# The summing stage of a graph network kernel: six one-hots in one instruction, two matrices joined, a new order on VectorE

### What is the reference?

```python
def gcn_and_head(h6_all, edge_index, edge_weight, W, b, W1, b1, W2, b2):
    row, col = edge_index                         # 100000 edges and one self-loop per node
    norm = dinv[row_sl] * ew_sl * dinv[col_sl]
    xw = h6_all @ W
    msgs = xw[col_sl] * norm[:, None]
    h7 = jax.ops.segment_sum(msgs, row_sl, num_segments=N) + b
    h = jax.nn.relu(h7 @ W1 + b1)
    return h @ W2 + b2
...
x = x + gcn_and_head(_layernorm(x), ...)
logits = _layernorm(x) @ router_w.T               # 8 experts
rw, re = jax.lax.top_k(softmax(logits), 2)        # gates, and the place of each row in its expert's list
```

### Which lines change?

- The six one-hots of a group are made by one VectorE instruction, which compares six broadcast receiver numbers with a broadcast counter row; it waits until all six tiles' earlier one-hots are used, and signals six at its end.
- Both later groups of a block (1 and 2) are made ahead of the routing's maximum; group 2 stood between the maximum and the gates.
- The head's first two matrices are multiplied once, at the end of the first stage (four transposes and four products on TensorE, copies on ScalarE, and the bias b carried through W1). The middle layer of the head is gone, on TensorE and on ScalarE.
- On TensorE the head's output comes after tile 8 instead of 11, the logits after 6 instead of 5, the ranks after 12 instead of 13.
- On VectorE the next block's group 0 is made ahead of the routing's places.

```diff
+            act.wait_ge(w_turned, 1)
+            nc.scalar.activation(turned_w.rearrange("p i m n -> p (i m n)"), PB[3][:, :], ACT.Copy).then_inc(w_turned_out, 1)
+            act.wait_ge(w_joined, 1)
+            nc.scalar.activation(GW[:, 0:512], PB[4][:, :], ACT.Copy)
+            for o in range(2):
+                nc.scalar.activation(KC[:, K_B1 + o:K_B1 + o + 1], PB[7][:, o:o + 1], ACT.Identity,
+                                     bias=KC[:, K_B1 + o:K_B1 + o + 1])
             phase_end(act)
...
                 if head is not None:
-                    head_layer(head, mid_mm, mid_t, 3, ACT.Identity, K_B, mid_made)
+                    head_layer(head, hid0_mm, hid_t, 2, ACT.Relu, K_B1, hid0_made)
                 if route is not None:
                     route_probs(route)
-                if head is not None:
-                    head_layer(head, hid0_mm, hid_t, 2, ACT.Relu, K_B1, hid0_made)
...
             def one_hots0(b, n, dmas, k):
                 dve.wait_ge(row_in[k], dmas + 16)
-                for u in range(UG * k, UG * (k + 1)):
-                    dve.wait_ge(row_used, n + u + 1)
-                    nc.vector.tensor_scalar(oneh_w[:, u, :], iota, back[:, u, D:D + 1], C[:, ds(b + C_NEG, 1)],
-                                            ALU.subtract, ALU.is_equal).then_inc(oh_made, 1)
+                dve.wait_ge(row_used, n + UG * (k + 1))
+                group = slice(UG * k, UG * (k + 1))
+                nc.vector.scalar_tensor_tensor(
+                    oneh_w[:, group, :], back[:, group, D:D + 1].broadcast_to([P, UG, P]), C[:, ds(b + C_NEG, 1)],
+                    iota.unsqueeze(1).broadcast_to([P, UG, P]), ALU.add, ALU.is_equal).then_inc(oh_made, UG)
...
                     one_hots0(b, n, dmas, 1)
+                    one_hots0(b, n, dmas, 2)
                 if route is not None:
                     route0_max(route)
-                if b is not None:
-                    one_hots0(b, n, dmas, 2)
-                if route is not None:
                     route0_gates(route)
                 if head is not None:
                     head_sum(head)
-                if route is not None:
-                    route0_places(route)
                 if b is not None:
                     more_rounds0(b, rounds, before)
                     if not last:
                         one_hots0(b + 1, dve.snap((before + rounds) * UW), dve.snap((before + rounds) * 16), 0)
+                if route is not None:
+                    route0_places(route)
...
+            pe.wait_ge(in_gw, 64)
+            pe.wait_ge(stats_made, 1)
+            for i in range(2):
+                for m in range(2):
+                    mm = pe.transpose(PB[3][:, (2 * i + m) * P:(2 * i + m + 1) * P], gw[0][:, i, m * P:(m + 1) * P], ident)
+            mm.then_inc(w_turned, 1)
...
+                    mm = pe.matmul(PB[4][:, i * D:(i + 1) * D], turned_w[:, i, m, :], gw[1][:, m, :], start=(m == 0),
+                                   stop=(m == 1))
+            mm.then_inc(w_joined, 1)
             phase_end(pe)
...
                     after[2] = [lambda: head_turn(head)]
-                    after[4] = [lambda: head_layer(head, agg_t_made, gw[0], agg_t, 3, mid_mm)]
-                    after[8] = [lambda: head_layer(head, mid_made, gw[1], mid_t, 2, hid0_mm)]
-                    after[11] = [lambda: head_out(head)]
+                    after[4] = [lambda: head_layer(head, agg_t_made, gw[0], agg_t, 2, hid0_mm)]
+                    after[8] = [lambda: head_out(head)]
                 if route is not None:
                     after[3] = [lambda: route_turn(route)]
-                    after[5] = [lambda: route_logits(route)]
-                    after[13] = [lambda: route_ranks(route)]
+                    after[6] = [lambda: route_logits(route)]
+                    after[12] = [lambda: route_ranks(route)]
```

More of the change, by code:

```diff
@@ L131, in build @@
         ext = R3[0:B, 3900:3902]
+        turned_w = R3[:, 4960:5472].rearrange("p (i m n) -> p i m n", i=2, m=2)
         rowf = R3[0:1, 4000:4000 + 8 * BK].rearrange("p (a b) -> p a b", a=8)
@@ L144, in build @@
         agg_in = R1[:, 8192:8192 + D]
-        agg_t, mid_t, hid_t = (R1[:, 8448 + D * i:8448 + D * (i + 1)].rearrange("p (k n) -> p k n", k=2) for i in range(3))
+        agg_t, hid_t = (R1[:, 8448 + D * i:8448 + D * (i + 1)].rearrange("p (k n) -> p k n", k=2) for i in range(2))
         x_norm0 = R1[:, 9216:9216 + D]
@@ L297, in build @@
         in_w0, in_wr, in_w1, in_small = sem("in_w0"), sem("in_wr"), sem("in_w1"), sem("in_small")
-        agg_begun, agg_ready, agg_turned, agg_t_made, mid_mm, mid_made, hid0_mm, hid0_made, head_y, head_added = (
-            sem("agg_begun"), sem("agg_ready"), sem("agg_turned"), sem("agg_t_made"), sem("mid_mm"), sem("mid_made"),
-            sem("hid0_mm"), sem("hid0_made"), sem("head_y"), sem("head_added"))
+        agg_begun, agg_ready, agg_turned, agg_t_made, w_turned, w_turned_out, w_joined, hid0_mm, hid0_made, head_y, head_added = (
+            sem("agg_begun"), sem("agg_ready"), sem("agg_turned"), sem("agg_t_made"), sem("w_turned"),
+            sem("w_turned_out"), sem("w_joined"), sem("hid0_mm"), sem("hid0_made"), sem("head_y"), sem("head_added"))
         var_made, rstd_made, norm0_made, norm0_added, x_turn_mm, x_turn_moved = (
@@ L1353, in _ @@
         def _(pe):
+            gw = [GW[:, 512 * i:512 * (i + 1)].rearrange("p (k o) -> p k o", k=2) for i in range(4)]
             pe.wait_ge(in_const, 32)
@@ L1380, in _ @@
             pe.matmul(PB[1][:, 0:B], ones, tot, start=True, stop=True).then_inc(bases_ready, 1)
+            pe.wait_ge(in_gw, 64)
[4 more added lines that the diff above has]
+            mm.then_inc(w_turned, 1)
+            for o in range(2):
+                for m in range(2):
+                    pe.matmul(PB[7][:, o:o + 1], gw[1][:, m, o * P:(o + 1) * P], KC[:, K_B + m:K_B + m + 1], start=(m == 0),
+                              stop=(m == 1))
+            pe.wait_ge(w_turned_out, 1)
+            for i in range(2):
+                for m in range(2):
+                    mm = pe.matmul(PB[4][:, i * D:(i + 1) * D], turned_w[:, i, m, :], gw[1][:, m, :], start=(m == 0),
+                                   stop=(m == 1))
+            mm.then_inc(w_joined, 1)
             phase_end(pe)
@@ L1408, in layer @@
                 mm.then_inc(signal, 1)
-            pe.wait_ge(in_gw, 64)
             pe.wait_ge(in_small, 112)
-            gw = [GW[:, 512 * i:512 * (i + 1)].rearrange("p (k o) -> p k o", k=2) for i in range(4)]
             def sum_round(b, n, after):
```

### What does the profiler show before the change?

How to read it: one execution, slowest core, us unless ns; L and a number is a source line. 1 busy time by engine, 2 the same in 40 slices (tenths; PEclk the granted TensorE clock), 3 DMA queues, 4 the chain that set the end, 5 groups by cost and what they waited for, 6 DMA issues and landing times.

```text
span 4251.4 us, 91251 instructions
## 1 busy us (share of the span) xinstructions
PE 3420.7 (80%) x18583; PEld 2753.7 (65%) x18584; DVE 2163.5 (51%) x7883; ACT 1421.5 (33%) x4436; POOL 2194.1 (52%) x2604
## 2 busy tenths in 40 slices
PE   4366666566665788888887979997999999999999
PEld 3344444454544666666666944444899999999998
DVE  8844444444443455555563434544455555555554
ACT  5144444444443111111113521121333334444444
POOL 1077777777776222222223233333766666666663
PEclk9877777778777898999898989998999999999999
DMA  4044444444443655555543433444333333333332
GB/s 132 8 137 140 141 141 140 141 141 145 143 142 121 211 159 156 156 155 158 153 146 121 132 110 149 155 152 162 97 96 97 95 96 96 96 95 96 96 96 58
DMA packets 306177, 537.86 MB, mean 127 GB/s; under 512 B 48530, under 2 KB 234005, under 8 KB 299628
## 3 DMA queue, kind: packets, MB, share of 16 engines
q1 hardware_dynamic: 204220, 266.85, 20.2%
q0 software_dynamic: 101808, 269.67, 19.4%
HBM read 341.67 MB, written 208.24 MB: 129 GB/s over the span
## 4 chain that ended last, share of the span: by engine, by line
PE 57%; issue 13%; DMA 11%; DVE 9%; POOL 3%; DVEq 3%; POOLq 2%; ACT 1%; SPq 0%; ACTq 0%
PE PS L1641 13%; DMA msgs_sorted<-R,idx 9%; PE PS L1584 9%; PE PS L1419 7%; PE PS L1525 7%; PE PS L1625 6%; PE PS L1399 3%; PE PS L1557 2%; PE PS L1546 2%; POOL msgs_sorted L495 2%; PE PS L1435 2%; DVE R L830 1%; DVE R L971 1%; ACT R L647 1%; PE PS L1442 1%
## 5 line engine op out<-in xcount | busy, mean ns | idle before, releaser
L495 POOL DMA_INDIRECT msgs_sorted<-R,idx x882 | 880.1, 998 | 291.4 <-issue 170.0
L607 POOL DMA_INDIRECT R<-hx_rows,idx x882 | 843.7, 957 | 343.7 <-issue 211.3
L781 ACT ACTIVATE R<-PS,KC 128x128 f32<-128x128 f32 x1176 | 432.4, 368 | 670.4 <-PE PS L1641 607.8
L1419 PE MATMUL PS<-R 128*128 128x256 f32 x1764 | 510.9, 419 | 133.3 <-DVE R L971 133.3
L1641 PE MATMUL PS<-R 128*128 128x128 f32 (+1 forms) x4704 | 598.9, 277 | 0.0
L1399 PE MATMUL PS<-R 128*128 x1764 | 595.1, 506 | 2.6 <-DVE R L947 1.8
L1641 PEld LDWEIGHTS PS<-R 128*128 128x128 f32 x4704 | 567.7, 192 | 31.1 <-ACT R L781 16.3
L647 ACT ACTIVATE R<-PS,R 128x256 f32<-128x256 f32 x882 | 414.4, 473 | 388.2 <-PE PS L1399 386.2
L1399 PEld LDWEIGHTS PS<-R 128*128 128x128 f32 x1764 | 450.4, 264 | 94.2 <-issue 3.7
L1391 PE MATMUL PS<-R 128*128 128x49 bf16 x882 | 140.7, 212 | 446.5 <-DVE R L940 446.5
L1419 PEld LDWEIGHTS PS<-R 128*128 128x128 f32 x1764 | 329.1, 206 | 215.5 <-DVE R L971 168.5
(11 more groups left out here) (283 smaller groups left out, 4737.6 us busy)
## 6 DMA issues: line engine op xcount, KB each, us to landing
R<-msgs_sorted SPq DMA_DIRECT2D x147, 792.0 KB, 4.6
R<-in_dst_rows SPq DMA_DIRECT2D x294, 192.0 KB
hx_rows<-R SPq DMA_DIRECT2D x49, 1024.0 KB, 3.9
msgs_sorted<-R,idx POOLq DMA_INDIRECT x882, 2.5
R<-hx_rows,idx POOLq DMA_INDIRECT x882, 2.7
R<-routed_rows SPq DMA_DIRECT2D x105, 128.0 KB, 2.0
expert_rows<-R POOLq DMA_DIRECT2D x105, 128.0 KB, 2.0
X<-in_x SPq DMA_DIRECT2D x7, 896.0 KB, 10.6
```

The costliest lines, as they stand in the source:

```text
L495: pool.indirect_dma_start(msgs, bass.IndirectOffsetOnAxis(ap=slot_idx(half, u), axis=0), msg[:, half, u, :], None, bounds_check=last_row, ...
L607: pool.indirect_dma_start(rows_in[:, u, :], None, hx, bass.IndirectOffsetOnAxis(ap=idx[:, u:u + 1], axis=0),).then_inc(got[u], 16)
L781: nc.scalar.activation((H1, H2)[layer][:, e % 2, m, :], PB[3 + i % 3][:, 0:P], ACT.Relu, bias=KC[:, k0:k0 + 1]).then_inc(hid1_moved, 1)
L1419: pe.matmul(PS[:, ds(b % 2, 1), 0:D], oneh_w[:, u, :], back[:, u, 0:D], start=(u == 0), stop=(u == UW - 1)).then_inc(row_used, 1)
```

### What were the times without the change?

| what | us |
|---|---|
| median of 3 runs (4251.25 to 4263.59) | 4251.38 |
| the profiled execution's own time | 4253.08 |
| its span | 4251.4 |
| TensorE matmul busy in the span | 3420.7 |
| VectorE busy in the span | 2163.5 |
| TensorE's products of one-hot and messages (line 1419), busy | 510.9 |
| VectorE's one-hots (line 971), busy | 258.1 |
| one 256-wide fused multiply and add on VectorE (line 979), in a step near the stage's end | 0.48 |
| a group's load from DRAM (line 422), median from issue to landing | 4.6 |

### What happened to the run time?

New time over old: 0.950, so faster.

The changed kernel takes 4041.33 us (median of 8 runs, 4040.11 to 4043.4) against 4251.78 us (median of 8 runs, 4246.27 to 4263.59): a ratio of 0.950, 95% interval 0.949 to 0.951. The whole gain lies in the summing stage. Between the first and the last of the head's transposes, 48 steps apart, there were 818.1 us before (1414.1 to 2232.2 us of the span); there are 602.4 us after.

A forecast was written before the change was run, and what follows sets the result against it. TensorE was taken as nearly always busy in plain steps, held up after jumps by VectorE's code loading. Savings of 152 us over 23 pairs and 5 in written-out steps, less 3 for joining, gave 4251 - 154, stated as 4095 us, range 4000 to 4165.

The forecast's parts named there:

- two idle gaps of VectorE after the jump: Summing stage, first step after the loop's jump back: VectorE idle 5.32 and 2.84 us, taken for loading of its code.
- if the first gap stays: Summing stage, step after the jump back: 5.32 us gap remains, second falls where TensorE has one-hots; 16 to 17 us.
- The likeliest case: First gap stays, second is hidden: step after the jump about 5 us less, 6.6 us a pair, 152 over 23 pairs.
- the step after the jump: Summing stage, first step after the loop of two jumps back: 21.99 us, forecast at 16 to 17.
- near 4000: Both VectorE gaps go with the shorter code: pairs save some 11 us, time near 4000 us.
- The loop's code is a good deal shorter: VectorE's summing loop: a group takes one instruction of about 1 us instead of six at 0.28.
- The plain step: Summing step not following a jump back, TensorE nearly always busy: 14.06 us, forecast 12.4, one head layer (1.25 us) less.
- The feared wait for group 2's load: Slower side: group 2's one-hots, now ahead of the routing, wait for a load taking 4.6 us after the block's last tile.
- the chain that was feared: VectorE's maximum, gates, sum and group 0 stretch each step by 1 us, gaps unchanged: 4300 us; chance of slower 0.04.
- Joining the matrices: End of the first stage, behind ScalarE's last rows: multiplying the head's matrices once adds about 3 us.

### Why the prediction held, and which step of it missed

The prediction was 4095 us, 4000 to 4165; the time is 4041.3 us, 210 us less than before where 156 were forecast.

**The main cause: code that was loaded anew at each jump back of VectorE's loop is no longer loaded.** The prediction named the two idle gaps of VectorE after the jump (5.32 and 2.84 us in one step) as the loading of code, because the second came in the middle of a group that one load brings. That held. Of the kernel's 135 instruction packets 23 are left, and with the old kernel's loop merely moved 36 instructions down its program, executing exactly what it did before, the kernel took 0.962 of the time (0.960 to 0.963). The other way round, the changed kernel with long code in a branch that is never taken took 0.949; with the loop moved by 234 instructions besides, it got 137 packets and a gap back (5.60 us in one step) and took 0.978. In the stage, the loading is 159.5 of the 215.7 us gained (818.1 us before, 658.6 with the loop moved, 602.4 after).

**The step that missed: "if the first gap stays".** The likeliest case had the first gap stay and the second hidden, 5 us gained in the step after the jump and 6.6 us in a pair of steps. But of the first gap only 1.64 us stayed, where the program reads the block's entry from its table, and of the second nothing. The step after the jump gained 7.3 us in the mean (20.75 us before, 13.44 after), and a pair of steps in the loop 9.6 (34.8 before, 25.2 after). The prediction did have this case, with "near 4000" and 11 us to a pair; the pair of which it took the price was 1.2 us longer than the mean one, and there are 22 jumps back, not 23. The time lies in the range because the range took in this case; the 4095 itself rested on a gap that did not stay.

**The reason given for it was only half of the truth.** "The loop's code is a good deal shorter" suggests that length decides. A loop longer than the old one (286 instructions against 274, waits not counted), placed 13 instructions further down, ran without gaps at 0.949, and the old one ran without them once it was moved. So length does not decide by itself, and where the loop lies does: the moved loops are the only runs that changed nothing else. The change altered both; it shortened the loop and, by shortening the written-out steps ahead of it, moved it. The reading that fits all the runs is that code comes in blocks at fixed places, and that a loop is loaded anew when it reaches into one block too many. The second gap puts a block's end some 11 instructions into the old loop.

The Trainium skill, "Runtime: NRT & Kernel Launch", section "Instruction fetch mechanics", says that most engines hold two blocks of 16 KiB, 256 instructions each, and that a taken branch to a block outside of these two stalls until it is fetched. The runs agree: by an estimate from that size and the built programs, the loops of the three kernels with gaps (the one before, the changed one with six one-hot instructions again, and the changed one with long code in the branch and its loop moved) reach into three blocks, and those of the five without gaps into two. By that size three blocks would also be six packets of 8.2 KB, where five are seen to a jump back; that is open, and the size of a block was not measured by itself. No short loop that begins just ahead of a block's end was run, and the three loops with gaps all begin so (by the same count 11, 11 and some 20 instructions ahead): that such a start is enough by itself is not ruled out.

**The plain step, 14.06 us, was forecast at 12.4, 1.6 us less; it is now 11.76, 2.3 less.** Of this 0.3 us came with the loading, as the plain step takes 13.79 us with the old loop moved. The head layer that is gone was sized at 1.25 us a step from the mean of all its matmuls; at the full granted clock it is 51.7 us in 49 steps, 1.06 us (TensorE's time in the head's layers is 103.5 us in the kernel before with nothing but the one-instruction one-hots changed, 51.8 after). With that layer gone and the new order the stage went from 652.8 to 602.4 us: TensorE's busy time in it fell by 38 us (615.3 to 577.5) and its idle time by 13. The two were not run apart, so what the new order brings by itself is not shown. One-instruction one-hots, where the loop is not loaded anew in either kernel, moved the stage by 4.4 us (657.2 to 652.8).

**The feared wait for group 2's load came, and cost little.** VectorE's one-hots wait 67.4 us for loads after, against 9.2 in the kernel with the old order and one-instruction one-hots. In a plain step TensorE does not see it: it is busy through all of the 11.74 us of the one read. In the step after the jump, where VectorE waits 1.64 us for the table and then 1.64 us for the load, TensorE is idle for 1.20 of 13.58 us, in waits for the gates, for one-hots and for the block's sum. So the chain that was feared does show, once in a pair; how much of it is the load's was not run apart. Over the stage TensorE is busy 577.5 of 603 us.

**Joining the matrices was priced at 3 us and cost none.** TensorE's first product of the scattering stage after it begins at 205.1 us instead of 205.4; ScalarE had idled through that time.

Some 5 us were given back elsewhere: the transposes of the expert stage took 214.4 us from first to last after, 209.8 before. It is not the executed work as such: the changed kernel with long code in a branch that is never taken executes the same, and took 209.8 there. The cause is open.

### What carries over to other kernels?

When an engine stands idle for "issue" right after a jump back, and once more a few instructions into the body, look at the queue of instruction packets: where five came for every jump here, the loop's code was being loaded anew. Code that is never executed counts as well, and so does where the loop begins; a shorter branch (149 us here) or a few instructions ahead of the loop (161 us) can each be worth more than the arithmetic saved. Before crediting a rewrite with its gain, move the old loop a little and time that.

### What did the runs show of the hardware that was not expected?

Thirty-six instructions that never run, placed ahead of a loop, took 3.8% off a kernel; 234 of them in the changed kernel, with long code in a branch not taken, added 3.1% (0.978 against 0.949). The stage had a mean granted clock of 0.91 of full speed (2.4 GHz) with the gaps, and 1.00 with the same work without them, so that 66 of the 159 us came from slower matmuls and not from waiting. In the step after the jump of the kernel before, the eight matmul records of a head layer that came after the gap took 1.91 us, at the lower of the clock's two levels (1.2 GHz), and 1.05 us where no gap had come ahead of them.

The old kernel with shorter code in a branch not taken and the one with its loop moved execute the same work and have summing stages of 657.2 and 658.6 us, and still their ratios differ by 0.3% (0.965 and 0.962). The difference lies behind that stage, in the expert stage: its transposes took 225.5 us from first to last with the shorter code and 207.7 us with the loop moved. Its cause is open.
